# Graph attention layer: moving one score chunk ahead of an attend on TensorE, and sending two halves by one DMA transpose

## Chip, cores and metric

The kernel runs on one core of one Trainium2 chip. The metric is the device time of one execution in microseconds, shown as the median of three runs.

## What is computed

The layer takes `x` (4096 rows of 128), a 4096x4096 adjacency matrix of int32, three 128x128 projections, two output matrices and a bias. There are two heads of width 64. Cut to what matters, the reference is:

```python
q = (x @ Wq).reshape(N, HEADS, DH); k = (x @ Wk).reshape(N, HEADS, DH); v = (x @ Wv).reshape(N, HEADS, DV)
scores = jnp.einsum('nhd,mhd->hnm', q * SCALE, k)
scores = jnp.where(adj[None, :, :] > 0, scores, NEG_INF)
attn = jax.nn.softmax(scores, axis=-1)
sat = jnp.einsum('hnm,mhd->nhd', attn, v).reshape(N, V_DIM)
out = jnp.concatenate([sat[:SIZE_U] @ weightr, sat[SIZE_U:] @ weightd], axis=0)
out = jax.nn.leaky_relu(out + bias, negative_slope=0.01)
x = _layernorm(x + out)
```

## The kernel before, in words

The 4096 rows are cut into 32 tiles of 128 rows. One head of one tile is a **unit**, and there are 64 units. Every fp32 quantity that goes through a fast matmul is split into an upper and a lower fp16 part. In the steady part each engine runs a hand-written order of work, one **slot** per unit. Four slots (two tiles, two heads each, in `slots`, L215) make a pair, and the pairs run in a loop on each engine (`Fori`). The first pairs and the last one are unrolled, and `r` is 0 or 1 for the first or second tile of a pair. What holds the engines together is semaphores alone.

For one unit the work goes like this.

- **Scores.** TensorE computes the 128x4096 scores in eight chunks of 512 columns, each by two matmuls (L650 for the upper part of q, L651 for the lower), into two PSUM banks in turn. Chunk j may only start when VectorE has taken chunk j-2 out of its bank. I call chunk j "score j" (`ahead(j)`, with score 0 issued at the end of the slot before).
- **Take.** VectorE takes each chunk by one custom instruction (`mask_max`, L488), which adds the mask, writes `rows` and keeps the maximum. I call this "take j". In a slot the scores and takes belong to the next tile of the same head. Takes 0, 1 and 3 also wait until TensorE has turned the part of `rows` that they write over, and take 4 until GpSimd has read it.
- **Shift and exp.** After take 7 VectorE works out the shift (L495), and ScalarE takes the exponential in two pieces (`exps`, L376): the last 1792 columns (the sent part) first, and the first 2304 columns (the turned part) later in the slot.
- **Turned part.** TensorE transposes it in three pieces of six 128-column blocks (`turn`, L660). ScalarE casts each piece to the upper part (`upper_turn`, L382), VectorE subtracts to get the lower one (`lower_turn`, L501), and TensorE multiplies both with v (`attend_turned`, L666 and L667). I number the pieces of a unit 0, 1 and 2.
- **Sent part.** GpSimd writes the upper part (`upper_send`, L294) and the lower part (`lower_send`, L300) of the last 1792 columns, SyncE sends each through a DMA transpose from SBUF to SBUF (`send`, L228 and L230), and TensorE attends with them two slots later, in two halves (`attend_sent`). GpSimd also issues the loads of the adjacency matrix, 512 KB each (L288), right after the lower part.
- **End of a tile.** In the slot of the second head (h = 1) TensorE projects the tile before (`project_sat`), ScalarE copies the result out (`projection_copy`, L399, queued behind the 2304-column exp), and VectorE and GpSimd finish the normalisation. SyncE stores the tile (`store`, L234), queued behind the slot's `send`.

The order around the change is that of `pair` on TensorE. In an h = 1 slot it is: score 1, turn piece 1, score 2, first half of the sent attend, score 3, turn piece 2, score 4, second half of the sent attend, score 5, projection, attend piece 2 of the unit before, score 6, attend piece 0, score 7, attend piece 1, turn piece 0 of the next unit, score 0 of the next slot. Attend piece 0 opens a fresh accumulation in the PSUM bank that also holds the projection, so for h = 1 it waits until ScalarE has copied that out:

```python
if i == 0:
    wait(pe, scaled, unit - 1)
    if h == 1:
        wait(pe, linear_ready, tile)
```

`send(unit + 1, ...)` on SyncE first waits until the transposed buffers of that head have been attended, then for the upper part, issues its transpose, then waits for the lower part and issues that one.

Of the kernel before, what the change touches and what calls it, by code (L numbers as in the profile page):

```python
# [5 lines left out]
ALU = mybir.AluOpType  # L6
# [3 lines left out]
F16 = mybir.dt.float16  # L10
# [3 lines left out]
P = 128  # L14
CHUNK = 512
BLOCKS = CHUNK // P
HEADS = 2
# [13 lines left out]
def gnn_layer(nc, x, adj, wq, wk, wv, weightr, weightd, bias, out):  # L31
# [9 lines left out]
    SENT_FROM = TURNS * TURN_BLOCKS  # L41
    SENT_BLOCKS = TILES - SENT_FROM
    SENT = SENT_BLOCKS * P
# [8 lines left out]
    with ExitStack() as ctx:  # L52
        def sb(name, shape, dt):
            return ctx.enter_context(nc.sbuf_tensor(name, shape, dt))

        def sem(name):
            return ctx.enter_context(nc.semaphore(name))
# [13 lines left out]
        rows = sb("rows", [P, HEADS, N], F32)  # L71
        p_hi = sb("p_hi", [P, 4, WIDTH], F16)
        p_lo = sb("p_lo", [P, 4, WIDTH], F16)
        d_hi = sb("d_hi", [P, HEADS, SENT], F16)
        d_lo = sb("d_lo", [P, HEADS, SENT], F16)
        dt_hi = sb("dt_hi", [P, HEADS, SENT_BLOCKS, P], F16)
        dt_lo = sb("dt_lo", [P, HEADS, SENT_BLOCKS, P], F16)

        k_hi_stage = p_hi[:, :, :].rearrange("p s c -> p (s c)")
        k_lo_stage = p_lo[:, :, :].rearrange("p s c -> p (s c)")  # L80
# [63 lines left out]
        lo_ready = sem("lo_ready")  # L144
        send_hi_ready = sem("send_hi_ready")
        send_lo_ready = sem("send_lo_ready")
        hi_sent = [sem(f"hi_sent{i}") for i in range(HEADS)]
        lo_sent = [sem(f"lo_sent{i}") for i in range(HEADS)]
        attended_turn = sem("attended_turn")
        attended_send = sem("attended_send")  # L150
        totals_ready = sem("totals_ready")
# [23 lines left out]
        def wait_apart(eng, s, value):  # L175

            if isinstance(value, int) and value <= 0:
                return
            eng.wait_ge(s, value)
            if not isinstance(value, int):  # L180
                eng.sem_inc(carrier[eng.engine.name], 1)
# [31 lines left out]
        TURN_COLS, SEND_COLS = slice(0, N - SENT), slice(N - SENT, N)  # L213
# [8 lines left out]
        @block.sync  # L222
        def _(sp):
            def send(unit, h, tile):

                wait_apart(sp, attended_send, unit - 1)
                wait_apart(sp, send_hi_ready, unit + 1)
                sp.dma_start_transpose(out=dt_hi[:, h, :, :], in_=d_hi[:, h, :]).then_inc(hi_sent[h], 16)  # L228
                wait_apart(sp, send_lo_ready, unit + 1)
                sp.dma_start_transpose(out=dt_lo[:, h, :, :], in_=d_lo[:, h, :]).then_inc(lo_sent[h], 16)  # L230

            def store(t, par):
                sp.wait_ge(normed_ready, t + 1)
                sp.dma_start(out_tiles[:, t, :], normed[:, par, :]).then_inc(stored[par], 16)  # L234

            per = TILES // X_LOADS
            for i in range(X_LOADS):
                sp.dma_start(x_rows[:, i * per:(i + 1) * per, :], x_tiles[:, i * per:(i + 1) * per, :])\
                  .then_inc(x_loaded[i], 16)
            for i, w in enumerate((wq, wk, wv)):  # L240
                sp.dma_start(w_in[:, i, :], w).then_inc(weights_loaded, 16)
            for r in range(2):
                sp.dma_start(w_q_twice[:, :, r, :], wq.rearrange("i (h d) -> i h d", h=HEADS)).then_inc(twice_loaded, 16)
            sp.dma_start(w_out[:, 0, :], weightr).then_inc(ends_loaded, 16)
            sp.dma_start(w_out[:, 1, :], weightd).then_inc(ends_loaded, 16)
            sp.dma_start(bias_rows[:, :], bias.partition_broadcast(P)).then_inc(ends_loaded, 16)

            for c in range(0, CH, STEP):

                cols = slice(c * CHUNK, (c + STEP) * CHUNK)  # L250
                for half, (ready, stage) in enumerate(((hi_split, k_hi_stage), (lo_split, k_lo_stage))):
                    sp.wait_ge(ready, jobs.index(("k", None, c, STEP)) + 1)
                    sp.dma_start(k_split[half * DH:(half + 1) * DH, 0, cols], stage[0:DH, cols])\
                      .then_inc(k_placed[c // STEP], 16)
            for half, stage in enumerate((k_hi_stage, k_lo_stage)):
                sp.dma_start(k_split[half * DH:(half + 1) * DH, 1, :], stage[DH:P, :]).then_inc(k_placed_second, 16)
            send(0, 0, 0)
            def pair(p, last):
                for k, h, r, unit, tile, _ in slots(p):
                    if not (last and k == 3):  # L260
                        send(unit + 1, 1 - h, tile + h)
                    if h == 1 and not (isinstance(p, int) and p == 0):
                        store(tile - 2, r)

            pair(0, False)
            with sp.Fori(1, PAIRS - 1) as p:
                pair(p, False)
            pair(PAIRS - 1, True)
            for t in (TILES - 2, TILES - 1):
                store(t, t % 2)  # L270
            sp.wait_ge(stored[0], 16 * PAIRS)
            sp.wait_ge(stored[1], 16 * PAIRS)

        @block.gpsimd
        def _(pool):
# [14 lines left out]
            def upper_send(unit, h, tile):  # L290

                wait_apart(pool, probs_send, unit + 1)
                wait_apart(pool, hi_sent[h], 16 * tile)
                nc.gpsimd.tensor_copy(d_hi[:, h, :], rows[:, h, SEND_COLS]).then_inc(send_hi_ready, 1)  # L294

            def lower_send(unit, h, tile):

                wait_apart(pool, lo_sent[h], 16 * tile)
                wait_apart(pool, send_hi_ready, unit + 1)
                nc.gpsimd.tensor_tensor(d_lo[:, h, :], rows[:, h, SEND_COLS], d_hi[:, h, :], ALU.subtract)\  # L300
                  .then_inc(send_lo_ready, 1)

            def sum_up(tile, par):
# [342 lines left out]
        def _(pe):  # L646
# [16 lines left out]
            def weigh(h, block, hi, lo, start, stop):  # L663

                v = v_split[:, block, h, :, :].rearrange("p s d -> p (s d)")
                nc.tensor.matmul(ps[:, SAT + h, 0:2 * DH], hi, v, start=start, stop=False, skip_group_check=True)  # L666
                return nc.tensor.matmul(ps[:, SAT + h, 0:DH], lo, v[:, 0:DH], start=False, stop=stop,  # L667
                                        skip_group_check=True)
# [13 lines left out]

            def attend_sent(unit, h, tile, half):
                if half == 0:
                    pe.wait_ge(hi_sent[h], 16 * (tile + 1))
                    pe.wait_ge(lo_sent[h], 16 * (tile + 1))
                for b in range(half * SENT_BLOCKS // 2, (half + 1) * SENT_BLOCKS // 2):
                    last = weigh(h, SENT_FROM + b, dt_hi[:, h, b, :], dt_lo[:, h, b, :], False, False)
                if half == 1:
                    last.then_inc(attended_send, 1)  # L690

# [26 lines left out]
            for kind, n in warm_pe:  # L718
                if kind == "score":
                    h, j = divmod(n, CH)  # L720
# [8 lines left out]
                what, h, c, chunks = jobs[n]  # L729
# [24 lines left out]
            def pair(p, last):  # L754
                first = isinstance(p, int) and p == 0
                for k, h, r, unit, tile, end in slots(p, last):
                    g = CH * unit + AHEAD
                    begun = not (first and k == 0)

                    def ahead(j):  # L760
                        if not end:
                            score(g + j, h, tile + 1, j)

                    n, s = TURNS * unit, TURNS * k
                    ahead(1)
                    turn(n + 1, s + 1, unit, h)
                    ahead(2)
                    if begun:
                        attend_sent(unit - 1, 1 - h, tile - 1 + h, 0)
                    ahead(3)  # L770
                    turn(n + 2, s + 2, unit, h)
                    ahead(4)
                    if begun:
                        attend_sent(unit - 1, 1 - h, tile - 1 + h, 1)
                    ahead(5)
                    if h == 1 and not (first and r == 0):
                        project_sat(tile - 1)
                    if begun:
                        attend_turned(n - 1, s - 1, unit - 1, tile - 1 + h, 1 - h)
                    ahead(6)  # L780
                    attend_turned(n, s, unit, tile, h)
                    ahead(7)
                    attend_turned(n + 1, s + 1, unit, tile, h)
                    if not (last and k == 3):
                        turn(n + 3, s + 3, unit + 1, 1 - h)
                    if not (last and k >= 1):
                        score(g + CH, 1 - h, tile + 1 + h, 0)
                    if h == 0 and begun:
                        turn_sat(tile - 1)
# [35 lines left out]
```

## Time and profile before

| What | Value |
|---|---|
| Median of 3 runs | 698.24 us (697.27 to 698.63) |
| Profiled execution, its own time | 697.6 us |
| Its span, first to last instruction | 695.9 us |
| Busy: TensorE matmul, VectorE, ScalarE, GpSimd | 90%, 86%, 69%, 60% of the span |
| Mean granted TensorE clock | 0.987 of full speed |

The profiled execution is told by its own time. The rows below come from that one execution; their times are microseconds from the start of the span. A row of the timeline gives start, duration, engine and line, the operation with what it writes and reads, how many, and in brackets the idle time of that engine just before and what seems to have ended it. PE is TensorE, DVE VectorE, ACT ScalarE, POOL GpSimd, and SPq the queue of SyncE.

### The profile page before, as it was taken

What the parts mean: (1) busy time and instruction counts of PE and PEld (TensorE: products, weight loads), DVE (VectorE), ACT (ScalarE), POOL (GpSimd) and SP (SyncE); (2) the same over time, 40 slices, a digit from 0 to 9 for tenths busy, and PEclk for the clock granted to TensorE, in tenths of its full rate; (3) what the DMA queues carried; (4) which work ended last, traced back from release to release, by engine and by line L of the source; (5) the groups of instructions that cost most, each with busy time, mean ns of one, the idle gap of its engine ahead of it and who ended that gap; (6) DMA issues with size and microseconds to landing.
All of it is one profiled execution on the core that took longest, in us unless ns stands there. A gap on an engine that the chain in (4) does not pass through costs nothing.

```text
span 695.9 us, 20341 instructions
## 1 busy us (share of the span) xinstructions
PE 624.1 (90%) x6672; PEld 460.8 (66%) x6672; DVE 601.9 (86%) x1636; ACT 479.8 (69%) x635; POOL 418.0 (60%) x294
## 2 busy tenths in 40 slices
PE   6597999999899999999999999999999999999984
PEld 4353677767676667766666667666666676767674
DVE  5477999999898989999898989989898989989962
ACT  4255777777676777776767676867676767777782
POOL 1031667776576566766676567756766577666651
PEclk9799999999999999999999999999999999999998
DMA  8914699998888898888888988888888888889652
GB/s 179 212 28 87 114 160 155 163 164 146 148 145 156 147 155 137 156 147 151 144 153 145 159 144 147 156 151 140 149 153 156 139 148 157 148 143 149 130 108 43
DMA packets 253253, 99.38 MB, mean 143 GB/s; under 512 B 235824, under 2 KB 244784, under 8 KB 252720
## 3 DMA queue, kind: packets, MB, share of 16 engines
q1 hardware_dynamic: 244448, 65.56, 48.5%
q0 software_dynamic: 8784, 33.56, 32.9%
q8 instruction: 11, 0.18, 0.1%
q14 instruction: 10, 0.08, 0.0%
HBM read 69.73 MB, written 2.10 MB: 103 GB/s over the span
## 4 chain that ended last, share of the span: by engine, by line
PE 60%; DVE 19%; issue 13%; DMA 3%; ACT 2%; DVEq 1%; POOL 1%; SPq 0%; POOLq 0%; ACTq 0%
PE ps L650 16%; PE ps L651 12%; PE ps L660 12%; PE ps L666 10%; DVE rows L488 9%; DVE p_lo L501 6%; PE ps L667 5%; PE ps L695 2%; PE ps L747 1%; DMA k_split<-p_lo 1%; DVE maxes L488 1%; PE ps L739 1%; DMA x_rows<-in_x_dram 1%; DVE active L511 1%; ACT rows L376 1%
## 5 line engine op out<-in xcount | busy, mean ns | idle before, releaser
L488 DVE CUSTOM_DVE_ANT_0 rows<-ps,mask 128x512 f32<-128x512 f32 x512 | 342.5, 685 | 48.2 <-PE ps L651 43.5
L382 ACT CAST p_hi<-ps 128x768 f16<-128x768 f32 x192 | 152.4, 794 | 171.7 <-PE ps L660 171.6
L376 ACT ACTIVATE rows<-rows,shift,exp_scale 128x1792 f32<-128x1792 f32 (+1 forms) x128 | 268.4, 2097 | 0.5 <-DVE shift L495 0.5
L300 POOL TENSOR_TENSOR d_lo<-rows,d_hi 128x1792 f16<-128x1792 f32 x64 | 230.8, 3606 | 10.8 <-POOL d_hi L294 8.6
L650 PE MATMUL ps<-k_split,q_hi 128*128 128x512 f16 x512 | 197.0, 385 | 36.4 <-DVE maxes L488 26.1
L294 POOL CAST d_hi<-rows 128x1792 f16<-128x1792 f32 x64 | 107.3, 1676 | 149.7 <-ACT rows L376 149.7
L651 PE MATMUL ps<-k_split,q_lo 128*128 128x512 f16 x512 | 195.1, 381 | 0.0
L501 DVE TENSOR_TENSOR p_lo<-ps,p_hi 128x768 f16<-128x768 f32 x192 | 181.5, 945 | 4.3 <-ACT p_hi L382 3.9
L660 PE MATMUL ps<-ident,rows 128*128 128x128 f32 x1152 | 160.1, 276 | 6.0 <-DVE q_lo L581 3.4
L660 PEld LDWEIGHTS ps<-ident,rows 128*128 128x128 f32 x1152 | 133.4, 141 | 31.5 <-DVE q_lo L581 4.3
L666 PE MATMUL ps<-v_split,p_hi 128*128 128x128 f16 x1152 | 123.3, 220 | 13.4 <-DVE p_lo L501 13.0
L666 PEld LDWEIGHTS ps<-v_split,p_hi 128*128 128x128 f16 x1152 | 102.4, 98 | 42.4 <-DVE p_lo L501 26.2
L667 PE MATMUL ps<-v_split,p_lo 128*128 128x64 f16 x1152 | 118.3, 193 | 0.0
L667 PEld LDWEIGHTS ps<-v_split,p_lo 128*128 128x128 f16 x1152 | 100.1, 98 | 15.1
L650 PEld LDWEIGHTS ps<-k_split,q_hi 128*128 (+1 forms) x512 | 49.9, 97 | 71.3 <-DVE maxes L488 53.0
L666 PE MATMUL ps<-v_split,dt_hi 128*128 128x128 f16 x896 | 93.2, 220 | 0.0
L667 PE MATMUL ps<-v_split,dt_lo 128*128 128x64 f16 x896 | 89.8, 193 | 0.0
L666 PEld LDWEIGHTS ps<-v_split,dt_hi 128*128 128x128 f16 x896 | 79.4, 98 | 14.4
L667 PEld LDWEIGHTS ps<-v_split,dt_lo 128*128 128x128 f16 x896 | 77.7, 98 | 14.4
L313 POOL TENSOR_TENSOR resid<-active,x_rows 128x128 f32<-128x128 f32 x32 | 14.3, 448 | 78.7 <-DVE active L511 75.3
L651 PEld LDWEIGHTS ps<-k_split,q_lo 128*128 (+1 forms) x512 | 50.4, 98 | 8.2 <-issue 1.9
L475 DVE TENSOR_SCALAR mask<-x_cols 128x2048 bf16<-128x2048 bf16 x58 | 40.2, 694 | 6.7 <-issue 5.6
(65 smaller groups left out, 456.3 us busy)
## 6 DMA issues: line engine op xcount, KB each, us to landing
x_cols<-in_adj_dram POOLq DMA_DIRECT2D x58, 512.0 KB, 5.8
mask<-in_adj_dram POOLq DMA_DIRECT2D x3, 1024.0 KB, 9.0
x_rows<-in_x_dram SPq DMA_DIRECT2D x4, 512.0 KB, 5.7
out_dram<-normed SPq DMA_DIRECT2D x32, 64.0 KB, 4.1
dt_hi<-d_hi SPq DMA_TRANSPOSE x64, 4.0
dt_lo<-d_lo SPq DMA_TRANSPOSE x64, 7.3
k_split<-p_hi SPq DMA_DIRECT2D x4, 128.0 KB, 9.0
k_split<-p_lo SPq DMA_DIRECT2D x4, 128.0 KB, 9.2
```

Source lines behind the costliest of these rows:

```text
L294: nc.gpsimd.tensor_copy(d_hi[:, h, :], rows[:, h, SEND_COLS]).then_inc(send_hi_ready, 1)
L300: nc.gpsimd.tensor_tensor(d_lo[:, h, :], rows[:, h, SEND_COLS], d_hi[:, h, :], ALU.subtract)\
L376: nc.scalar.activation(rows[:, h, c], rows[:, h, c], ACT.Exp, bias=shift[:, h:h + 1], scale=exp_scale[:, :], accum_out=sums[:, par, h, par ...
L382: nc.scalar.copy(p_hi[:, s % 4, 0:TURN_WIDTH], turned_probs(s)).then_inc(hi_ready, 1)
L475: nc.vector.tensor_scalar(mask[:, par, c], src, 0.0, MASKED, ALU.is_le, ALU.mult).then_inc(masked, 1)
L488: nc.vector.tensor_tensor_reduce(out=rows[:, h, c], in0=ps[:, SCORE + j % 2, :], in1=mask[:, tile_par, c], scale=1.0, scalar=2 * MASKED, o ...
L501: nc.vector.tensor_tensor(p_lo[:, s % 4, 0:TURN_WIDTH], turned_probs(s), p_hi[:, s % 4, 0:TURN_WIDTH], ALU.subtract)\
L650: nc.tensor.matmul(ps[:, SCORE + j % 2, :], q_hi[:, h, tile_cols], k_split[:, h, c], start=True, stop=False)
L651: nc.tensor.matmul(ps[:, SCORE + j % 2, :], q_lo[:, h, tile_cols], k_split[:, h, c], start=False, stop=True)\
L660: last = nc.tensor.transpose(turned_probs(s)[:, b * P:(b + 1) * P], rows[:, h, c], ident[:, :])
L666: nc.tensor.matmul(ps[:, SAT + h, 0:2 * DH], hi, v, start=start, stop=False, skip_group_check=True)
L667: return nc.tensor.matmul(ps[:, SAT + h, 0:DH], lo, v[:, 0:DH], start=False, stop=stop, skip_group_check=True)
```

## The change

On TensorE, score 7 of an h = 1 slot is issued before attend piece 0 instead of behind it; the h = 0 slots keep their order. On the sent path, the two fp16 buffers become one (`d_parts`, both parts of a head side by side), and so do the transposed ones (`dt_parts`). SyncE waits for the lower part alone and issues one DMA transpose of 3584 columns in place of two of 1792. One semaphore per head replaces two, for TensorE's wait ahead of the sent attend and for GpSimd's wait ahead of the next upper part.

```diff
-        d_hi = sb("d_hi", [P, HEADS, SENT], F16)
-        d_lo = sb("d_lo", [P, HEADS, SENT], F16)
-        dt_hi = sb("dt_hi", [P, HEADS, SENT_BLOCKS, P], F16)
-        dt_lo = sb("dt_lo", [P, HEADS, SENT_BLOCKS, P], F16)
+        d_parts = sb("d_parts", [P, HEADS, 2, SENT], F16)
+        dt_parts = sb("dt_parts", [P, HEADS, 2, SENT_BLOCKS, P], F16)
...
                 wait_apart(sp, attended_send, unit - 1)
-                wait_apart(sp, send_hi_ready, unit + 1)
-                sp.dma_start_transpose(out=dt_hi[:, h, :, :], in_=d_hi[:, h, :]).then_inc(hi_sent[h], 16)
                 wait_apart(sp, send_lo_ready, unit + 1)
-                sp.dma_start_transpose(out=dt_lo[:, h, :, :], in_=d_lo[:, h, :]).then_inc(lo_sent[h], 16)
+                sp.dma_start_transpose(out=dt_parts[:, h, :, :, :].rearrange("p s b k -> p (s b) k"),
+                                       in_=d_parts[:, h, :, :].rearrange("p s c -> p (s c)")).then_inc(sent[h], 16)
...
                 wait_apart(pool, probs_send, unit + 1)
-                wait_apart(pool, hi_sent[h], 16 * tile)
-                nc.gpsimd.tensor_copy(d_hi[:, h, :], rows[:, h, SEND_COLS]).then_inc(send_hi_ready, 1)
+                wait_apart(pool, sent[h], 16 * tile)
+                nc.gpsimd.tensor_copy(d_parts[:, h, 0, :], rows[:, h, SEND_COLS]).then_inc(send_hi_ready, 1)
...
-                wait_apart(pool, lo_sent[h], 16 * tile)
                 wait_apart(pool, send_hi_ready, unit + 1)
...
                 if half == 0:
-                    pe.wait_ge(hi_sent[h], 16 * (tile + 1))
-                    pe.wait_ge(lo_sent[h], 16 * (tile + 1))
+                    pe.wait_ge(sent[h], 16 * (tile + 1))
...
                     ahead(6)
-                    attend_turned(n, s, unit, tile, h)
+                    if h == 0:
+                        attend_turned(n, s, unit, tile, h)
                     ahead(7)
+                    if h == 1:
+                        attend_turned(n, s, unit, tile, h)
                     attend_turned(n + 1, s + 1, unit, tile, h)
```

## Rows read from the trace of the kernel before

**Rows 1.** Page, head: span of the profiled execution and busy time of each engine.

```profile
span 695.9 us, 20341 instructions
...
PE 624.1 (90%) x6672; PEld 460.8 (66%) x6672; DVE 601.9 (86%) x1636; ACT 479.8 (69%) x635; POOL 418.0 (60%) x294
```

**Rows 2.** Waits, whole span: engine, line, releaser: us in total, times, longest.

```profile
DVE rows L488 <- PE ps L651: 43.5, 65, 5.0
```

**Rows 3.** Timeline of VectorE, second head's slot, first tile of a pair.

```profile
314.28 0.08 DVE L488 DVE_READ_ACCUMULATOR2_ANT maxes<- 128x1 f32 x1
...
315.16 0.69 DVE L488 CUSTOM_DVE_ANT_0 rows<-ps,mask 128x512 f32<-128x512 f32 x1 [0.79 <-PE ps L651]
...
317.05 0.68 DVE L488 CUSTOM_DVE_ANT_0 rows<-ps,mask 128x512 f32<-128x512 f32 x1
...
319.75 0.95 DVE L501 TENSOR_TENSOR p_lo<-ps,p_hi 128x768 f16<-128x768 f32 x1
320.81 0.69 DVE L488 CUSTOM_DVE_ANT_0 rows<-ps,mask 128x512 f32<-128x512 f32 x1
```

**Rows 4.** Timeline of TensorE, the same stretch.

```profile
313.01 0.38 PE L651 MATMUL ps<-k_split,q_lo 128*128 128x512 f16 x1
313.86 0.22 PE L666 MATMUL ps<-v_split,p_hi 128*128 128x128 f16 x1 [0.48 <-DVE p_lo L501]
...
314.37 0.38 PE L650 MATMUL ps<-k_split,q_hi 128*128 128x512 f16 x1
...
315.31 0.85 PE L660 MATMUL ps<-ident,rows 128*128 128x128 f32 x6
...
316.00 0.38 PE L650 MATMUL ps<-k_split,q_hi 128*128 128x512 f16 x1
...
319.71 0.82 PE L660 MATMUL ps<-ident,rows 128*128 128x128 f32 x6
```

**Rows 5.** Timeline of ScalarE, the same stretch.

```profile
313.47 0.25 ACT L399 COPY linear<-ps 128x128 f32<-128x128 f32 x1
...
316.27 0.80 ACT L382 CAST p_hi<-ps 128x768 f16<-128x768 f32 x1 [1.91 <-PE ps L660]
...
318.85 0.79 ACT L382 CAST p_hi<-ps 128x768 f16<-128x768 f32 x1
```

**Rows 6.** Timeline, one tile on, where the loop jumps back: score 0, take 0.

```profile
335.53 0.38 PE L650 MATMUL ps<-k_split,q_hi 128*128 128x512 f16 x1
...
337.08 0.68 DVE L488 CUSTOM_DVE_ANT_0 rows<-ps,mask 128x512 f32<-128x512 f32 x1
```

**Rows 7.** Timeline of VectorE: first and last of 26 such takes in the loop.

```profile
156.88 0.69 DVE L488 CUSTOM_DVE_ANT_0 rows<-ps,mask 128x512 f32<-128x512 f32 x1 [0.79 <-PE ps L651]
...
651.15 0.69 DVE L488 CUSTOM_DVE_ANT_0 rows<-ps,mask 128x512 f32<-128x512 f32 x1 [0.79 <-PE ps L651]
```

**Rows 8.** Timeline in the unrolled part, tile 2: score 0 and take 0.

```profile
119.67 0.38 PE L650 MATMUL ps<-k_split,q_hi 128*128 128x512 f16 x1
...
120.44 0.69 DVE L488 CUSTOM_DVE_ANT_0 rows<-ps,mask 128x512 f32<-128x512 f32 x1
```

**Rows 9.** Timeline: a lower part's transpose issued, and TensorE's first attend with it.

```profile
304.80 3.03 SPq L230 DMA_TRANSPOSE dt_lo<-d_lo  x1
...
318.24 0.22 PE L666 MATMUL ps<-v_split,dt_hi 128*128 128x128 f16 x1
```

**Rows 10.** DMA issues: times, median us to landing; then the queue alone, 680 to 683.5.

```profile
dt_hi<-d_hi SPq DMA_TRANSPOSE x64, 4.0
dt_lo<-d_lo SPq DMA_TRANSPOSE x64, 7.3
...
q1 hardware_dynamic: 1824, 0.46, 69.3%
```

**Rows 11.** Timeline, end of the run: last transpose issued, and its first attend.

```profile
679.19 1.54 SPq L230 DMA_TRANSPOSE dt_lo<-d_lo  x1
...
683.95 0.22 PE L666 MATMUL ps<-v_split,dt_hi 128*128 128x128 f16 x1
```

More of the change, by code:

```diff
@@ L146, in gnn_layer @@
         send_lo_ready = sem("send_lo_ready")
-        hi_sent = [sem(f"hi_sent{i}") for i in range(HEADS)]
-        lo_sent = [sem(f"lo_sent{i}") for i in range(HEADS)]
+        sent = [sem(f"sent{i}") for i in range(HEADS)]
         attended_turn = sem("attended_turn")
@@ L292, in upper_send @@
                 wait_apart(pool, probs_send, unit + 1)
-                wait_apart(pool, hi_sent[h], 16 * tile)
-                nc.gpsimd.tensor_copy(d_hi[:, h, :], rows[:, h, SEND_COLS]).then_inc(send_hi_ready, 1)
+                wait_apart(pool, sent[h], 16 * tile)
+                nc.gpsimd.tensor_copy(d_parts[:, h, 0, :], rows[:, h, SEND_COLS]).then_inc(send_hi_ready, 1)
             def lower_send(unit, h, tile):
-                wait_apart(pool, lo_sent[h], 16 * tile)
                 wait_apart(pool, send_hi_ready, unit + 1)
-                nc.gpsimd.tensor_tensor(d_lo[:, h, :], rows[:, h, SEND_COLS], d_hi[:, h, :], ALU.subtract)\
+                nc.gpsimd.tensor_tensor(d_parts[:, h, 1, :], rows[:, h, SEND_COLS], d_parts[:, h, 0, :], ALU.subtract)\
                   .then_inc(send_lo_ready, 1)
@@ L684, in attend_sent @@
                 if half == 0:
-                    pe.wait_ge(hi_sent[h], 16 * (tile + 1))
-                    pe.wait_ge(lo_sent[h], 16 * (tile + 1))
+                    pe.wait_ge(sent[h], 16 * (tile + 1))
                 for b in range(half * SENT_BLOCKS // 2, (half + 1) * SENT_BLOCKS // 2):
-                    last = weigh(h, SENT_FROM + b, dt_hi[:, h, b, :], dt_lo[:, h, b, :], False, False)
+                    last = weigh(h, SENT_FROM + b, dt_parts[:, h, 0, b, :], dt_parts[:, h, 1, b, :], False, False)
                 if half == 1:
```

## Prediction

> **What bounds the kernel now.** I read the page's head first, then the waits, then the timelines of VectorE, TensorE and ScalarE over one slot. TensorE and VectorE are both busy for most of the span [rows 1], so the question is which wait between them ends last. Of VectorE's waits on TensorE, nearly all stand ahead of the takes, 43.5 us in 65 waits [rows 2]. The largest that repeats is the one before take 7 of the second head's slot: VectorE idles 0.79 us there, in 26 tiles of the loop, always the same [rows 7]. The timelines show why [rows 3 to 5]. TensorE finishes score 6 (its second matmul starts at 313.01) and then does nothing until 313.86, when attend piece 0 begins. The row names a lower part of VectorE as what ended that, but the wait in the code is on the projection's copy, and ScalarE ends that copy at 313.47 + 0.25 = 313.72, just 0.14 ahead. Score 7 is queued behind that attend though it needs nothing of it: it starts at 314.37, and take 7 at 315.16, while take 6 was over at 314.28. So a chunk that could be ready is late by 315.16 - 314.28 = 0.88 us, of which I count 0.87.
>
> **Part 1, score 7 moved.** What moves is two matmuls and two weight loads; they pass one wait and twelve short matmuls on TensorE, and no DMA. The bank of score 7 is free once take 5 is over; a lower part (0.95) and take 6 (0.69) come after that and end at 314.36 [rows 3], so that is at about 312.8. Score and attends then read off [rows 4]: attend piece 0 takes 314.37 - 313.86 = 0.51, and from score 7 to the turn it is 315.31 - 314.37 = 0.94, so the score takes 0.43 and attend piece 1 0.51. Score 6 occupies TensorE to about 313.23, and score 7 fits between there and 313.66, in time that is now idle. Its take can start 0.79 after it (314.37 to 315.16), at 314.02, hence right behind take 6: gain for VectorE 0.87. Attend piece 0 still starts at 313.86, as the copy sets it.
>
> What is late next is TensorE's own chain behind the attend: it only loses the 0.43 of score 7. The turn starts at 314.88, score 0 of the next slot at 316.00 - 0.43 = 315.57, and take 0 can start 0.79 later, at 316.36. VectorE would want it at 317.05 - 0.87 = 316.18. So take 0 moves by **0.69**, not 0.87. Two further chains could hold the slot. ScalarE's upper part of piece 1 is behind the turn through an exp: it ends at 318.85 + 0.79 - 0.43 = 319.21, where the lower part would be wanted at 319.75 - 0.69 = 319.06 [rows 3, 5]. That 0.15 does not reach take 3: take 3 writes over what turn piece 2 reads, and starts 1.10 behind that turn (319.71 to 320.81), so it is wanted at 320.12, and the lower part, begun at 319.24, is over by 320.19 with its full 0.95; I leave the 0.07 to the range. From take 3 on the slot and the next one move as a whole, since their takes are released by takes before them.
>
> In every second tile VectorE's loop jumps back: take 0 comes 337.08 - 317.05 = 20.03 after the one before, while TensorE's score 0 is 335.53 - 316.00 = 19.53 after its own [rows 3, 4, 6]. TensorE then has 0.50 more to spare, and take 0 (ready from 335.53 - 0.43 + 0.79 = 335.89, wanted at 336.21) gains the whole **0.87**. In the unrolled part take 0 can start at 119.67 - 0.43 + 0.79 = 120.03 instead of 120.44, so it gains **0.41** [rows 8].
>
> The 26 tiles from 156.88 to 651.15 alternate, beginning without the jump and ending where the loop is left: 13 x 0.69 = 8.97, 12 x 0.87 = 10.44, and the last 0.7. Tiles 1 to 3 give 3 x 0.41 = 1.2. The 30th, with no next scores behind it, passes on the 0.43 of its chain. Sum **21.7 us**.
>
> **Part 2, one transpose.** SyncE issues once per unit, when the lower part is ready. That is when it issues the second one now, so the upper part leaves about 2.5 us later, past GpSimd's lower part. The store behind it on SyncE comes later by the longer issue; its buffer is wanted two tiles on. Now an upper part lands 4.0 after issue, a lower part 7.3, as it runs beside the adjacency load; alone one moves its data in 69.3% of 3.5 = 2.4 us [rows 10]. One of both has no row. Bounds: 7.3 if the upper part adds nothing, 2 x 7.3 = 14.6 if everything doubles; I take 7.3 + 2.4 = **9.7**, since only the data doubles. It is wanted 318.24 - 304.80 = 13.4 later [rows 9]; part 1 brings that nearer by up to 0.69 + 0.87 - 0.43 = 1.1, to 12.3. So it is hidden with 2.6 to spare. TensorE waits on one semaphore instead of two, GpSimd's next upper part of the same head (and the lower part and the load queued behind it) waits for a landing two slots back, both at nothing by the same cover. If that is gone, rival 4 gives the price. Each saved issue and wait lies on SyncE or GpSimd, neither on the path: nothing.
>
> At the end there is no cover. The last lower part is issued at 679.19 and its attend starts at 683.95, behind TensorE's other work [rows 11]; both come 0.43 earlier. Alone, the pair lands 4.0 + 2.4 = 6.4 after issue (bounds 4.0 and 8.0): 685.16 against 683.52, a loss of **1.6** (0 to 3.2).
>
> The Trainium skill, "DMA: Bandwidth & Descriptors", section "Latency and other measured facts", gives a DMA transpose some 261 GB/s; by that the pair's 0.92 MB would be an estimated 3.5 us of data, the loss 0.4 and the sum 1.2 better. The row's 0.46 MB in 2.4 us is 190 GB/s, and the sum stays with the row.
>
> **Sum.** 21.7 - 1.6 = 20.1. The profiled execution took 697.6 (0.6 below the median of 698.24; the 1.7 outside its span stay): 697.6 - 20.1 = 677.5, and I say **677**.
>
> **Rivals.**
> 1. ScalarE's chain (turn, upper part, exp, upper part, lower part) holds every tile to 0.43. For it: 319.64 to 319.75 leaves only 0.1 of slack now [rows 3, 5]. Against: take 3 is released by the turn. 30 x 0.43 = 12.9, less 1.6: 686.
> 2. Take 0 isn't held by TensorE, as the attend starts a little earlier: 30 x 0.87 = 26.1, less 1.6: 673. Against: the copy's end.
> 3. The copy isn't what attend piece 0 waits for (the row names VectorE), so score 7 pushes the attend back by its 0.43. The turn stays at 315.31, and take 0 can start at 316.79 instead of 317.05: 0.26 in the 13 tiles without the jump, 0.7 in the others at most. 13 x 0.26 to 30 x 0.26, less 1.6: 696 to 691.
> 4. Slower: the joint transpose comes too late. It decides from a landing 12.3 us after issue on; TensorE then stands ahead of the sent attend, with score 3 and turn piece 2 queued behind it. The distance holds one such place, so it grows with the slot: of each us too late a half stays, in 62 slots. The 20.1 are gone at 2 x 20.1 / 62 = 0.65 over, at 12.95; at 14.6 it is 62 x 1.15 = 71, so 748. For it: the lower part beside a load takes nearly twice the time of one alone. Against: the spare 2.6.
> 5. The change does nothing that can be told (0.2%, 1.4 us, is about what a measurement of this kernel can tell): what is saved at take 7 is waited for at take 0 and the end takes the rest.
>
> On rival 4 the Trainium skill speaks against the change, in the same page's "Rules for kernel authors": to issue a DMA early and wait late. Here the upper part leaves later; the rows give it 12.3 us for an expected 9.7.
>
> **How the numbers follow.** The forecast 0.52, rival 1 0.17, rival 2 0.11, rival 3 0.08, rival 4 0.08, rival 5 0.04. Faster: 0.52 + 0.17 + 0.11 + 0.08 = 0.88; same 0.04; slower 0.08. The range takes the forecast with rivals 1 and 2, together 0.80: from 673 less the 1.6 of an end that costs nothing, 671, to 686 plus the 1.6 of one at its upper bound, 688.
>
> **What would show it.** Right: the idle time before take 7 is gone and 0.1 to 0.3 stands before take 0 in the tiles without the jump; score 7 precedes the attend without moving it against the copy; periods of two tiles shorten by some 1.56 from 39.56 (19.53 + 20.03); one transpose per unit lands in 9 to 11 us, and no wait stands at the sent attend but the last. Wrong: TensorE idle before the sent attend in every slot, or VectorE idle ahead of lower part 1 and take 3.

## The result and the profile after

The changed kernel takes 680.37 us (median of four runs, 679.9 to 681.19), beside 697.75 for the kernel before on the same chip: a ratio of 0.9753, with a 95% interval of 0.9735 to 0.9771. The forecast was 677.0 in a range of 671 to 688. The profiled execution took 681.19, its span is 679.4.

The page's head, span and busy time of each engine (before: [rows 1]):

```profile
span 679.4 us, 20095 instructions
...
PE 623.7 (92%) x6672; PEld 462.4 (68%) x6672; DVE 601.6 (89%) x1636; ACT 480.1 (71%) x635; POOL 420.5 (62%) x294
```

The busy times are those of before within 3 us, in a span that is 16.5 shorter. So no work became faster; idle time went.

The waits, whole span (us in total, times, longest):

```profile
DVE rows L483 <- PE ps L646: 22.4, 39, 6.6
...
PE ps L661 <- DMA dt_parts<-d_parts: 3.0, 1, 3.0
```

The first answers to [rows 2]: 43.5 us in 65 waits became 22.4 in 39. The second is new, and it stands once: TensorE waits for a sent part only at the very end.

The timeline of VectorE in the second head's slot, first a tile without the loop's jump (takes 6, 7, 0 and 3, the last at 313.23), then one with it (take 0 at 328.63):

```profile
306.78 0.68 DVE L483 CUSTOM_DVE_ANT_0 rows<-ps,mask 128x512 f32<-128x512 f32 x1
307.39 0.68 DVE L483 CUSTOM_DVE_ANT_0 rows<-ps,mask 128x512 f32<-128x512 f32 x1
...
309.07 0.28 DVE L506 SCALAR_TENSOR_TENSOR active<-linear 128x128 f32<-128x128 f32 x1
309.46 0.69 DVE L483 CUSTOM_DVE_ANT_0 rows<-ps,mask 128x512 f32<-128x512 f32 x1
...
313.23 0.69 DVE L483 CUSTOM_DVE_ANT_0 rows<-ps,mask 128x512 f32<-128x512 f32 x1
...
327.82 0.69 DVE L470 TENSOR_SCALAR mask<-x_cols 128x2048 bf16<-128x2048 bf16 x1 [0.47 <-issue]
...
328.63 0.69 DVE L483 CUSTOM_DVE_ANT_0 rows<-ps,mask 128x512 f32<-128x512 f32 x1
```

Take 7 (307.39) now starts 0.61 behind the start of take 6 (306.78), with no idle time between them; the 0.79 of [rows 3, 7] is gone. Take 0 (309.46) starts 0.39 behind the start of the short operation ahead of it; before, that distance was 0.20 (316.85 to 317.05). So 0.19 of the 0.87 is given back there: take 0 waits for score 0 (308.68 in the timeline below), 0.78 after its start. Where the loop jumps, the distance is still 0.20 (328.43 to 328.63, the 0.47 of the jump stands ahead of it), and nothing is given back.

TensorE and ScalarE over the same stretch (answering to [rows 4, 5]):

```profile
306.33 0.38 PE L645 MATMUL ps<-k_split,q_hi 128*128 128x512 f16 x1
306.57 0.25 ACT L394 COPY linear<-ps 128x128 f32<-128x128 f32 x1
306.97 0.22 PE L661 MATMUL ps<-v_split,p_hi 128*128 128x128 f16 x1
...
307.99 0.85 PE L655 MATMUL ps<-ident,rows 128*128 128x128 f32 x6
308.68 0.38 PE L645 MATMUL ps<-k_split,q_hi 128*128 128x512 f16 x1
```

Score 7 (306.33) fills the time in which TensorE stood, and attend piece 0 (306.97) starts 0.15 behind the end of the copy (306.57 + 0.25); before it was 0.14. The copy still sets the attend.

The sent path, DMA issues (answering to [rows 10]; times, median us from issue to landing):

```profile
x_cols<-in_adj_dram POOLq DMA_DIRECT2D x58, 512.0 KB, 5.8
...
dt_parts<-d_parts SPq DMA_TRANSPOSE x64, 8.9
```

Behind these medians, the two DMA queues in the stretches 301 to 302.5 and 303.5 to 305 (packets, MB, share of 16 engines). The load is on q0 and was issued at 298.19, the joint transpose on q1 at 298.37:

```profile
q0 software_dynamic: 64, 0.26, 99.2%
q1 hardware_dynamic: 10, 0.00, 1.3%
...
q1 hardware_dynamic: 1549, 0.40, 123.6%
```

The transpose moves next to nothing until the load is through, and then all of it at once. Behind a load it lands 8.9 after issue, and its first attend follows 12.3 after issue (298.37 to 310.66): 3.4 to spare.

The end of the run, timeline of SyncE and TensorE (answering to [rows 11]):

```profile
658.11 4.26 SPq L225 DMA_TRANSPOSE dt_parts<-d_parts  x1
...
665.94 0.23 PE L661 MATMUL ps<-v_split,dt_parts 128*128 128x128 f16 x1 [2.96 <-DMA dt_parts<-d_parts]
```

The same end by stretches (us; busy us of PE, PEld, DVE, ACT and POOL with their instructions; granted clock; DMA share; GB/s):

```profile
663.00:666.00 3.00, 0.06 (x1) 0.07 (x2) 0.74 (x4) 0.00 (x0) 0.55 (x1) 1.00 0.32 68
666.00:669.30 3.30, 3.24 (x40) 3.02 (x40) 0.00 (x0) 0.02 (x1) 0.00 (x0) 0.51 0.00 0
```

The same view of the kernel before, at its last attends:

```profile
684.00:686.00 2.00, 1.81 (x43) 1.66 (x40) 0.85 (x4) 0.15 (x1) 0.55 (x1) 1.00 0.11 33
```

The last joint transpose lands 7.8 after issue. TensorE idles 2.96 for it, and the 40 matmuls of the last attends then run at a granted clock of 0.51, the lower of the two levels (1.2 instead of 2.4 GHz): 3.3 us, where 43 matmuls fitted into 2.0 before.

To keep these apart I cut every profiled execution in three: to VectorE's first reciprocal of the softmax sums (L501, in the kernel before L506; its time varies from run to run by the first loads, 74.0 to 76.1 in most), from there to its last one (31 tiles), and the rest of the span. All later readings use this cut; "pair" is the period of two tiles in the loop.

| Kernel | pair | first to last reciprocal | rest of the span |
|---|---|---|---|
| before | 39.57 | 604.28 | 16.55 |
| after | 38.01 | 582.75 | 21.18 |
| order alone | 38.00 | 582.71 | 16.5 |
| transpose alone | 39.57 | 604.38 | 22.3 |

So the steady part gained 21.5, and the end gave back 4.6.

### The profile page after: what moved, and what is told of

It is laid out like the page before. It is cut to its first block, busy times and chain, and to the rows that moved or that the text cites. A ratio compares the mean times of both kernels' runs of the same rounds, so it can differ in the third digit from the quotient of the medians.

```text
span 679.4 us, 20095 instructions
## 1 busy us (share of the span) xinstructions
PE 623.7 (92%) x6672; PEld 462.4 (68%) x6672; DVE 601.6 (89%) x1636; ACT 480.1 (71%) x635; POOL 420.5 (62%) x294
## 4 chain that ended last, share of the span: by engine, by line
PE 69%; DVE 15%; issue 8%; DMA 4%; ACT 1%; DVEq 1%; POOL 1%; SPq 0%; POOLq 0%; ACTq 0%
PE ps L645 18%; PE ps L655 15%; PE ps L646 14%; PE ps L661 11%; DVE rows L483 9%; PE ps L662 6%; PE ps L689 2%; DVE p_lo L496 2%; DMA k_split<-p_lo 2%; PE ps L741 1%; DMA dt_parts<-d_parts 1%; PE ps L733 1%; DMA x_rows<-in_x_dram 1%; DVE maxes L483 1%; DVE q_lo L576 1%
## 5 line engine op out<-in xcount | busy, mean ns | idle before, releaser
L483 DVE CUSTOM_DVE_ANT_0 rows<-ps,mask 128x512 f32<-128x512 f32 x512 | 340.6, 685 | 27.3 <-PE ps L646 22.4
L295 POOL TENSOR_TENSOR d_parts<-rows,d_parts 128x1792 f16<-128x1792 f32 x64 | 230.8, 3607 | 10.0 <-POOL d_parts L290 8.7
L290 POOL CAST d_parts<-rows 128x1792 f16<-128x1792 f32 x64 | 107.3, 1677 | 151.4 <-ACT rows L371 151.4
L661 PE MATMUL ps<-v_split,p_hi 128*128 128x128 f16 x1152 | 119.6, 220 | 1.3
L662 PE MATMUL ps<-v_split,p_lo 128*128 128x64 f16 x1152 | 115.4, 193 | 0.0
L661 PE MATMUL ps<-v_split,dt_parts 128*128 128x128 f16 x896 | 94.2, 221 | 3.0 <-DMA dt_parts<-d_parts 3.0
L661 PEld LDWEIGHTS ps<-v_split,dt_parts 128*128 128x128 f16 x896 | 80.2, 99 | 17.5 <-DMA dt_parts<-d_parts 3.1
L662 PE MATMUL ps<-v_split,dt_parts 128*128 128x64 f16 x896 | 90.8, 194 | 0.0
L662 PEld LDWEIGHTS ps<-v_split,dt_parts 128*128 128x128 f16 x896 | 78.3, 98 | 14.4
```

The lines of the kernel that those rows point to most:

```text
L290: nc.gpsimd.tensor_copy(d_parts[:, h, 0, :], rows[:, h, SEND_COLS]).then_inc(send_hi_ready, 1)
L295: nc.gpsimd.tensor_tensor(d_parts[:, h, 1, :], rows[:, h, SEND_COLS], d_parts[:, h, 0, :], ALU.subtract)\
L483: nc.vector.tensor_tensor_reduce(out=rows[:, h, c], in0=ps[:, SCORE + j % 2, :], in1=mask[:, tile_par, c], scale=1.0, scalar=2 * MASKED, o ...
```

## Experiments

**The two halves of the change.** The order alone, on the kernel before:

```diff
-                    attend_turned(n, s, unit, tile, h)
+                    if h == 0:
+                        attend_turned(n, s, unit, tile, h)
                     ahead(7)
+                    if h == 1:
+                        attend_turned(n, s, unit, tile, h)
```

> Only score 7 moved; the two transposes of before. Theory (all the gain is the order's, and the joint transpose costs only at the end): two tiles take 38.0 us as in the changed kernel, the last stretch (from the last reciprocal of VectorE to the end) is back at about 16.5 us against 21.2 in the changed kernel, and the time is 697.7 - 21.5 = 676.2. Rival A (the joint transpose has a share in the gain of the loop): two tiles take over 38.2 us and the time is 680 or more. Rival B (the longer end comes with the order): two tiles at 38.0, but the end at 20 or more, and 680.

Measured: 676.1 (675.24 to 677.02), ratio 0.9689 (0.9675 to 0.9702). The transpose alone is the changed kernel with the old order:

```diff
-                    if h == 0:
-                        attend_turned(n, s, unit, tile, h)
+                    attend_turned(n, s, unit, tile, h)
                     ahead(7)
-                    if h == 1:
-                        attend_turned(n, s, unit, tile, h)
```

> Only the joint transpose; score 7 behind the attend as before. Theory: two tiles take 39.56 us as before, the last stretch is 20 to 21 us instead of 16.5, and the time is 697.7 + 4 = 701 to 702, slower than before. Rival A: two tiles take less than 39.4 and the time is below 697. Rival B (the longer end comes with the order): the end stays at 16.5 and the time at 697.7.

Measured: 703.11 (701.75 to 703.23), ratio 1.0074 (1.006 to 1.0087). The table above has the stretches: the order gives the whole gain, and the joint transpose costs 0.1 in the steady part and over 5 at the end. TensorE's timeline there:

```profile
686.65 0.29 PE L661 MATMUL ps<-v_split,dt_parts 128*128 128x128 f16 x1 [2.98 <-DMA dt_parts<-d_parts]
```

And the stretch behind it, columns as above:

```profile
686.60:690.00 3.40, 3.35 (x40) 3.17 (x40) 0.00 (x0) 0.00 (x0) 0.00 (x0) 0.50 0.00 0
```

The same idle time and the same lower clock stand there without the new order, so the end loss belongs to the transpose. It is 5.7 here and not 4.6: the clock stays at 0.50 to the end of TensorE's work (690 to 694), while in the changed kernel it is back at 1.00 from 670.2 on. The order alone beats the changed kernel by 4.3 us.

**The end: two transposes for the last unit only.** Everywhere else the joint one stays.

```diff
+            def send_last(unit, h):
+                sp.wait_ge(attended_send, unit - 1)
+                for part, ready in enumerate((send_hi_ready, send_lo_ready)):
+                    sp.wait_ge(ready, unit + 1)
+                    sp.dma_start_transpose(out=dt_parts[:, h, part, :, :], in_=d_parts[:, h, part, :])\
+                      .then_inc(sent_last[part], 16)
...
+                    if last and k == 2:
+                        send_last(unit + 1, 1 - h)
```

> The changed kernel, but the last unit alone is sent by two transposes, the upper part ahead of the lower as before. Theory: the joint transpose is hidden in all other units, so the time is that of the order alone, 676 to 677, TensorE's idle time ahead of the last sent attend (2.96 us in the changed kernel) is gone, and its clock in the last attends is at the upper level. Rival (the end is long for another reason): 680 as the changed kernel.

Measured: 676.26 (675.47 to 676.79), ratio 0.9689 (0.9676 to 0.9702): the time of the order alone. Steady part 582.69, rest 16.6. So all 63 other joint transposes cost nothing that shows, and the whole loss is that of the last one.

**The end: how much of it is the clock.** TensorE gets 13 matmuls of 512 columns into free banks while it waits, so it does not stand still:

```diff
+            pe.wait_ge(scores_taken, CH * UNITS)
+            for i in range(13):
+                nc.tensor.matmul(ps[:, SCORE + i % 2, :], q_hi[:, 0, 0:P], k_split[:, 0, 0:CHUNK], start=True, stop=True)
             attend_sent(UNITS - 1, 1, TILES - 1, 0)
```

> The changed kernel, with 13 matmuls of 512 columns into a score bank that nobody reads any more, just ahead of the last sent attend, where TensorE stands idle for 2.96 us. They take no longer than the wait. Theory (the idle time costs twice: by the late landing, and by the clock that falls behind it): the landing stays where it is, but the last 40 attends go at the upper clock in about 1.9 us instead of 3.3, so 1.4 less than the changed kernel: 679.0. Rival (the slower attends don't come from the idle time): no change, 680.4, or more if the matmuls outlast the wait.

A stretch of this kernel, with the last of the added matmuls and nearly all of the last attends:

```profile
663.00:666.00 3.00, 2.85 (x45) 2.01 (x44) 0.00 (x0) 0.00 (x0) 0.00 (x0) 1.00 0.01 1
```

The clock stays at the upper level, and the rest of the span is 19.74 instead of 21.18: 1.44 less. The landing is again 7.8. So 1.44 is what the lower clock cost. That the added matmuls kept it away is not shown, as the kernel held until take 2 (below) has no such matmuls, idles as long, and keeps its clock too:

```profile
665.39 0.23 PE L663 MATMUL ps<-v_split,dt_parts 128*128 128x128 f16 x1 [2.97 <-DMA dt_parts<-d_parts]
```

```profile
665.40:667.30 1.90, 1.87 (x40) 1.72 (x40) 0.00 (x0) 0.00 (x0) 0.00 (x0) 1.00 0.00 0
```

Its rest of the span is 19.73. The six profiled executions with the joint transpose at the end and nothing added all idle there, for 2.89 to 3.01. In two of them (held until take 2 and until take 5, rest 19.73 and 19.74) the clock stays at 1.00 through the last attends. In the other four it falls: by the start of the attends in three (21.18, 22.29, 21.03), in the middle of them in one (20.98). What decides it no run shows. The median with the added matmuls, 679.58 (678.19 to 680.73, ratio 0.9732 to 0.9759), is 0.8 below that of the change, but the two intervals overlap and settle nothing either.

**The end: does the store behind it delay the landing?** The last transpose lands 7.8 after issue, while others without a load beside them land after 6.1. In the changed kernel a store leaves on the same queue before it is through. Here it waits for the landing:

```diff
+                    if last and k == 3:
+                        sp.wait_ge(sent[1], 16 * TILES)
                     if h == 1 and not (isinstance(p, int) and p == 0):
                         store(tile - 2, r)
```

> The changed kernel, in which the store behind the last transpose leaves only when that has landed. Theory: the last landing of 7.8 us is 6.2 of its own and 1.6 from other packets on the same engines; if the store's are those, it lands 6.2 after its issue, TensorE's idle time ahead of the last sent attend goes from 2.96 to 1.4, and the stretch behind the last reciprocal from 21.2 to about 19. Rival, the instruction fetch alone holds it: still 7 to 7.8, and the stretch is 20.5 to 21.5 as before.

SyncE's timeline:

```profile
657.71 4.26 SPq L225 DMA_TRANSPOSE dt_parts<-d_parts  x1
665.44 0.34 SPq L230 DMA_DIRECT2D out_dram<-normed  x1
```

The DMA queues in the stretch 663.2 to 664.6 (packets, MB, share):

```profile
q8 instruction: 1, 0.02, 4.2%
q1 hardware_dynamic: 26, 0.00, 1.9%
```

It still lands after 7.7, the rest of the span is 20.98, and the one run took 680.58: the rival. 0.91 of its 0.92 MB had moved by 663.2, some 2.2 ahead of the landing. What stands in between is one instruction packet of 16 KB on one DMA engine (a fetch of instructions) and the last 26 of the transpose's packets. In the changed kernel that instruction packet takes 0.96 (from 663.76) on its engine, and the last packets of the transpose's queue run behind it, from 664.70 to 665.16. The semaphore of a transpose counts 16 steps. For the last one in the changed kernel, 15 steps had come by 664.24, 6.1 after issue, and the 16th came at 665.89, 1.66 later. The transpose before it (issued at 648.93) has a fetch at 654.64 as well; there too 15 steps came within 6.2, and the 16th 1.58 later. In both, the fetch starts 0.5 ahead of the 15th step. Seven others have a fetch earlier between issue and landing, and their 16th step comes 0.01 behind the 15th. In the 55 with no fetch it comes 0.01 behind by the median, 0.69 at most. The fetch itself was not taken away, so that it holds the 16th step is likely, but not shown.

**The cover in the loop.** Each transpose but those of the last pair is held by SyncE until VectorE has a certain take of the next slot, and nothing else changes:

```diff
-            def send(unit, h, tile):
+            def send(unit, h, tile, late=False):
...
+                if late:
+                    wait_apart(sp, scores_taken, CH * unit + AHEAD + 2 + 1)
```

That is take 2. With `AHEAD + 4` it is take 4, with `AHEAD + 5` take 5.

> The changed kernel, with the joint transpose held back until VectorE has done take 2 of the next slot, about 4.5 us later than now. Theory (what makes it land 8.9 us after issue is the adjacency load beside it, so a later issue lands sooner after it; cover 12.2 us from the lower part to the attend): lands 5.5 to 7 us after issue, so at 10 to 11.5 after the lower part, and two tiles still take 38.0 us, 680. Rival (the landing is 8.9 after issue whenever it is issued): 1.2 us too late in each slot, half of which stays by my law, 0.6 x 58 = 35 more, 715.

> The same, held back until take 5 of the next slot, about 7.7 us later than in the changed kernel. Theory (rival 4 of the prediction as a law: of each us beyond the cover of 12.2 a half stays in every slot): with a landing 6.3 after issue it is 1.7 too late, 0.85 a slot, 58 slots, 49 more, 729; up to 770 if the next adjacency load slows it. TensorE idles ahead of the sent attend in every slot. Rival (all of the lateness stays): 100 more, 780. Rival (it hides behind other waits): below 690.

> The changed kernel with each transpose held until take 4 of the slot behind it, between the two that were held until takes 2 and 5. By the rows of the one held until take 2, it is issued 2.3 us later than there, lands 0.8 us after the sent attend wants it, and 0.3 ahead of GpSimd's next upper part. My law of the prediction (half of each us too late stays, TensorE being the only one that waits): 62 x 0.4 = 25, 702. All of it stays: 62 x 0.8 = 50, 727. The wait on GpSimd and the meeting with the next load make it run away from the first delay on, as in the one held until take 5: over 800.

All three are single runs. Held until take 2 (issued 4.6 behind the end of the lower part, 307.17 to 311.82): 679.08, pair 38.00. No loss, as the cover says. The transposes' landings (minimum, median, maximum):

```profile
DMA to landing us min/median/max: 6.0/6.1/7.8
```

6.1 instead of 8.9, as they start when the load is through; the 7.8 is the one at the end. Held until take 5: 992.14, pair 58.75. Held until take 4, which is earlier and should have been milder: 1207.84, pair 76.19. Both are far outside what my law gave (729 to 770, and 702 to 727); the third case that I had put down for take 4, over 800, named the wait on GpSimd and the meeting with the next load, which the rows show, but not the circle in which they stand. The timeline of the kernel held until take 4, over one slot:

```profile
304.25 10.60 SPq L227 DMA_TRANSPOSE dt_parts<-d_parts  x1
304.48 0.58 POOL L286 DMA_DIRECT2D x_cols<-in_adj_dram  x1
...
316.96 0.29 PE L663 MATMUL ps<-v_split,dt_parts 128*128 128x128 f16 x1 [6.35 <-DMA dt_parts<-d_parts]
317.07 1.68 POOL L292 CAST d_parts<-rows 128x1792 f16<-128x1792 f32 x1 [8.86 <-DMA dt_parts<-d_parts]
...
318.91 1.49 PE L657 MATMUL ps<-ident,rows 128*128 128x128 f32 x6
...
320.67 0.69 DVE L485 CUSTOM_DVE_ANT_0 rows<-ps,mask 128x512 f32<-128x512 f32 x1 [7.59 <-PE ps L657]
...
321.44 0.69 DVE L485 CUSTOM_DVE_ANT_0 rows<-ps,mask 128x512 f32<-128x512 f32 x1
...
322.23 12.92 SPq L227 DMA_TRANSPOSE dt_parts<-d_parts  x1
322.47 0.60 POOL L286 DMA_DIRECT2D x_cols<-in_adj_dram  x1
```

Read it in a circle. The transpose issued at 304.25 lands 12.7 later and releases TensorE's sent attend (316.96). Score 3 and turn piece 2 (318.91) are queued behind that attend, take 3 (320.67) behind the turn, take 4 (321.44) behind take 3, and the next transpose (322.23) is held for take 4. So each transpose can only be issued 5.3 after the one before has landed: the slot is one landing plus 5.3 (18.0 here, 19.05 by the mean of the pair), and no growth of the slot gives cover back. A part of the 5.3 is the clock: from 317 to 321 it is granted at 0.50, and turn piece 2 takes 1.49 where it took 0.82 in [rows 4]. The same landing also releases GpSimd's next upper part (317.07), and its lower part and load follow 5.4 behind, so that the load (322.47) is issued beside the next transpose in every slot. The kernel held until take 5 closes the same circle: landing 8.6, next issue 6.1 behind it, 14.7 a slot, and 4 x 14.7 = 58.8 is its pair. Score 2, for which take 2 waits, stands ahead of the sent attend on TensorE, and so the kernel held until take 2 has no circle. The waits of the kernel held until take 5 (us in total, times, longest) show both waiters:

```profile
POOL d_parts L292 <- DMA dt_parts<-d_parts: 332.9, 60, 8.0
...
PE ps L663 <- DMA dt_parts<-d_parts: 233.4, 61, 5.6
```

So these two runs do not measure rival 4: a transpose that is late by itself, without being held for something behind its own attend, was not tried, and the law "a half stays" is left open.

**What is late next.** With the order alone as the base, three edits ask what holds take 3, and one whether the first head gains too. First, VectorE's reciprocal and offset go from ahead of take 3 to behind take 4:

```diff
-                    if h == 1:
-                        invert_sums(tile, r)
                     take(1)
-                    if h == 1 and not first:
-                        offset_of(tile - 2, r)
                     take(2)
...
                     take(4)
+                    if h == 1:
+                        invert_sums(tile, r)
+                    if h == 1 and not first:
+                        offset_of(tile - 2, r)
```

> The order alone (676.1), and VectorE's two small operations of the second head's slot (reciprocal, offset) moved between takes 4 and 5, where it idles 0.24 us. They cost 0.08 and 0.12 us where they stand. Theory (take 3 is released by turn piece 2, which follows take 1 through score 3; so what is saved between take 1 and take 2 is waited for at take 3, and only the reciprocal's 0.08 counts): 30 x 0.08 = 2.4 less, 673.7. Rival (VectorE's own work sets take 3, as in rival 2 of the prediction): 30 x 0.2 = 6 less, 670.1.

Measured: 674.43 (673.54 to 675.24), ratio 0.9668 (0.9653 to 0.9683), pair 37.89: 0.055 a tile. The timeline of VectorE and TensorE, the second head's slot:

```profile
319.58 0.69 DVE L488 CUSTOM_DVE_ANT_0 rows<-ps,mask 128x512 f32<-128x512 f32 x1
320.17 0.82 PE L660 MATMUL ps<-ident,rows 128*128 128x128 f32 x6
320.19 0.95 DVE L501 TENSOR_TENSOR p_lo<-ps,p_hi 128x768 f16<-128x768 f32 x1
...
321.26 0.69 DVE L488 CUSTOM_DVE_ANT_0 rows<-ps,mask 128x512 f32<-128x512 f32 x1
```

Take 3 starts 1.09 behind the turn (320.17 to 321.26), as it did before (1.10, [rows 3, 4]): the turn holds it, and what VectorE saves ahead of it is mostly lost. Second, the turn goes ahead of score 3, in both heads:

```diff
-                    ahead(3)
                     turn(n + 2, s + 2, unit, h)
+                    ahead(3)
```

> The order alone (676.1), and turn piece 2 issued ahead of score 3 instead of behind it, in both heads' slots. It needs only the lower part of piece 0, which is there earlier. Theory (take 3 is held by the turn): take 3 then follows its lower part directly, 0.07 us sooner in the second head's slot and up to 0.19 in the first's; the exp and the copy come about 0.7 sooner, so attend piece 0 and take 0 gain the 0.18 that TensorE holds them back in every second tile: 15 x (2 x 0.26 + 0.18) = 10.5 less, 665.6. Rival (the lower part, not the turn, sets take 3, as rival 1 of the prediction has it): at most the 0.18 of every second tile, 2.7 less, 673.4, or more than 676 if score 3 becomes late.

Measured: 667.87 (667.85 to 668.51), ratio 0.9576 (0.9563 to 0.959), pair 37.40: 0.60 less, beside 0.70 expected. Third, both together:

> The order alone with both later edits: the turn piece 2 ahead of score 3 in both heads, and the reciprocal and the offset between takes 4 and 5. With the turn early, take 3 is no longer released by TensorE, so the two small operations (0.08 and 0.12 of VectorE ahead of take 3) should now count in full, since they fall into the 0.24 of idle time that is left before take 5: pair 37.40 - 2 x 0.2 = 37.0, 667.9 - 29 x 0.2 = 662.1. Rival, take 3 is still held by TensorE, by score 3 behind the turn: only 0.055 a tile as before, pair 37.29, 666.3.

Measured: 662.69 (662.64 to 663.09), ratio 0.9501 (0.9488 to 0.9514), pair 37.03. VectorE's timeline:

```profile
318.22 0.16 DVE L506 RECIPROCAL inverse<-total 128x2 f32<-128x2 f32 x1
318.30 0.20 DVE L530 TENSOR_SCALAR offset<-moments,rstd 128x1 f32<-128x1 f32 x1
318.55 0.69 DVE L488 CUSTOM_DVE_ANT_0 rows<-ps,mask 128x512 f32<-128x512 f32 x1
```

The two small operations lie between takes 4 and 5, in time that was idle, and now they count in full (37.40 - 37.03 = 0.37 a pair, of 0.40). The edit that gave 0.055 a tile while the turn held take 3 gives 0.185 once it doesn't. This version beats both kernels, the changed one by 17.7 us (662.69 for 680.37). Last, score 7 ahead of attend piece 0 in both heads:

```diff
-                    if h == 0:
-                        attend_turned(n, s, unit, tile, h)
                     ahead(7)
-                    if h == 1:
-                        attend_turned(n, s, unit, tile, h)
+                    attend_turned(n, s, unit, tile, h)
```

> The order alone, but score 7 ahead of attend piece 0 in the slots of both heads. Theory: take 7 of a first head's slot has no idle time ahead of it, as there is no projection to be copied, so a chunk that comes earlier is not taken earlier: no change against the order alone, pair 38.00, 676.1 within 0.2%. Rival, attend piece 0 now ends 0.43 later in that slot and holds what comes behind it (the next turn by the buffer of the cast): up to 0.43 a tile, pair 38.9, 689.

Measured: 677.14 (675.78 to 677.33), ratio 0.9703 (0.969 to 0.9716), pair 38.02: no change that can be told from the order alone. The first head's slot has no copy to wait for and nothing to gain.

## Why the prediction came out as it did

**The order, 21.7: it held, at 21.5.** The pair shortened by 1.56, the number forecast. A tile without the jump went from 19.53 to 18.85, which is the 0.69 with the 0.19 given back at take 0, and one with the jump from 20.03 to 19.15, the 0.87. The three unrolled tiles gave 0.26, 0.36 and 0.44 where I had 0.41 each; the next to last tile gave 0.63 and the last 0.41, for 0.7 and 0.43.

**Its rivals.** ScalarE's chain (rival 1) would have held a tile to 0.43, and the rows show 0.68 and 0.88. Take 0 not held (rival 2) would have given 0.87 in both kinds of tile, and the 0.19 stands there. The copy still sets the attend, so rival 3 falls. No change (rival 5) is out of the interval.

**The joint transpose in the loop: hidden, as forecast.** Landing 9.7 was forecast and 8.9 measured (just under the 9 to 11 that I had named as a sign), for a cover of 12.3. The sum behind the 9.7 was not what happens, though: it let the transpose run beside the load and take 2.4 more for its second half. The rows show it waiting for the load and then moving 0.40 MB in 1.5, so the 9.7 came near by luck. The kernel with the transpose alone lost 0.1 in the steady part, and the one held 4.6 later still lost nothing. The second waiter, GpSimd, does cost nothing while the cover lasts. Rival 4 did not come about, and its price stays open, as the section above says.

**The end, 1.6: the term that was mis-sized, at 4.6.** The forecast step was a landing 6.4 after issue and the attends at their old pace. The transpose lands after 6.1 where no load runs beside it (the kernel held until take 2), so that estimate was fair; at the end it took 7.8, which moves the last attends by 3.1 and not 1.6 (665.94 - 658.22 = 7.7 behind the last reciprocal, beside 683.95 - 679.35 = 4.6). The 40 matmuls of the attends then took 1.3 to 1.4 more at the lower clock, a term that I did not have. Together that is 4.5 of 4.6. Where the clock stayed up, as in the kernel held until take 2, the end cost 3.2 (19.73 - 16.55), so of the 4.6 only 3.1 to 3.2 comes with every execution. The bounds, 0 to 3.2, came from the transfer alone and had no place for a lower clock behind the wait. The 3.0 too few at the end make nearly all of the 3.4 between 677.0 and 680.37.

The Trainium skill, "DMA: Bandwidth & Descriptors", section "Latency and other measured facts", gives a DMA transpose some 261 GB/s where the middle dimension is not contiguous. The last one moved its 0.92 MB from about 659 to 663.6, some 200 GB/s, so the trace does not agree, and the measurement decides for the row's rate here. By the page's rate the end would have cost an estimated 0.4.

## What to carry to other kernels

A transfer that is hidden in a loop has no cover behind the last iteration; price that one by itself, allow for a lower clock of TensorE behind its wait (1.44 here, in some executions and not in others), and leave the last iteration in its old form if that is cheaper (676.26 for 680.37). When an instruction is moved out of a wait, look at once for the next one that holds the same engine: the same 0.2 of saved work was worth 0.055 a tile ahead of a turn that held take 3, and 0.185 when the turn had been moved. And do not hold a transfer for something that stands behind its own consumer on the consumer's queue: that closes a circle, and a slot of the loop then takes one landing plus the way back.

## What the hardware showed unexpectedly

One and the same joint transpose lands after 6.1 with no load beside it, 8.9 when it is issued 0.2 behind an adjacency load, and 12.7 when it is issued 0.2 ahead of one (304.25 and 304.48 above; all medians). In the last case neither goes at its pace: the loads land after 12.0, beside 5.8 in the changed kernel. The queues of the kernel held until take 4, in the stretches 306 to 308 and 308 to 310:

```profile
q0 software_dynamic: 49, 0.20, 101.4%
q1 hardware_dynamic: 332, 0.08, 32.6%
...
q0 software_dynamic: 63, 0.22, 70.7%
q1 hardware_dynamic: 325, 0.08, 26.8%
```

Load and transpose together move 0.29 and 0.30 MB in 2 us, 143 to 150 GB/s, where the transpose alone behind a load moved 0.40 MB in 1.5 us. The Trainium skill, "DMA: Bandwidth & Descriptors", section "Queues, rings and completion order", has each DMA engine go round the queues packet by packet; that both queues advance here agrees with it. The transpose just behind the load, with 10 packets beside 64, does not look like such turns; why it waits almost entirely no run settles.

The granted clock of TensorE was at its lower level (0.51 and 0.50) in the stretch behind 2.96 and 2.98 us of idle time at the end (the changed kernel and the transpose alone), and at 1.00 behind 2.97 and 3.01 us of it (held until take 2 and take 5). The same attends behind the same wait thus took 1.4 us more in one execution than in another.
